# Splitting the chunk loop of a state-space layer into two stages with a spill between them

## The chip, the cores and the metric

One Trainium2 chip, all 8 cores. Each core computes one of 8 batch rows of 2048 tokens with the same weights; the cores don't talk to each other. The time is the device time of the slowest core, in microseconds (us).

## The reference

A layer in three parts, each behind a layer norm and added to its input: a feed-forward product, a state-space (Mamba-2 like) mixer, and the feed-forward product again. The change touches the core of the mixer alone, cut here to what it computes:

```python
# H=128 heads, P=64, G=8 groups, N=128, chunks of CS=128 tokens
Gm   = einsum('bclhn,bcshn->bclsh', C, B)            # scores in a chunk
M    = Gm * exp(segment_sum(A_dt))                   # decay mask
Y_diag = einsum('bclsh,bcshp->bclhp', M, x_dt)
states = einsum('bclhn,bclhp->bchpn', B_decay, x_dt) # of one chunk
states = running sum over chunks, decayed            # state before chunk c
Y_off  = einsum('bclhn,bchpn->bclhp', C, states) * exp(A_cumsum)
y = Y_diag + Y_off + D * x
y = y * rsqrt(mean(y*y) + EPS) * norm_w
y = y * silu(gate)
return y @ out_proj_w.T
```

## The kernel before

Each engine has its own instruction stream, written out by hand, with semaphore counts as waits. Phases follow each other: first feed-forward, layer norm and input projection (which writes `gates` and `xcs` to HBM in bf16), then `emit_phase_c`, then the output projection `phase_d` (which reads `ygs`), then the second feed-forward.

`emit_phase_c` is the mixer's core. A first loop over the 16 chunks (c) computes the decays. The main loop then takes chunk after chunk, and in each:

- Start-up. VectorE scales and scans (`adt_t`, `acs`, `decp`), ScalarE takes `sdf` and `decf`, TensorE transposes them and makes the scores, and VectorE copies (`sdT`, `decayT`, `dtT`, `Gsb`, `BTsb`).
- 16 rounds r of 8 heads. TensorE: `psZ` (C times the old state `STsb`, only for c >= 1), `psL` (log decays), a transpose of x into `psT`, the transpose of `Zs` into `psY`, then `Msb` times `xdt` added to it, then the state product `psSt`. ScalarE: `Lt` and `Lex` from `psL`. VectorE: `Zs`, `xdt`, `xdd`, `Msb`, and, one round late, `rec_yev`: the state update of `Ssb` (f32) and the output `Ybf` (bf16). In chunk 0 there is no state, and a transpose of zeros (`zeroB`) opens `psY` in the place of `Zs`.
- Statistics: 8 times `y2st` on VectorE with a sum on TensorE, then `rrow`, `rrowB`, `RSTD`.
- Transposes of the new state: 8 times `Sbfst` on ScalarE, 8 transposes, and the copy into `STsb` on VectorE.
- Gating, 8 times: ScalarE makes `sgst` (Silu of the gates in `gtb`), VectorE makes `t1st` twice and `ygst`, SyncE writes `ygst` to `ygs` in 8 DMAs of 32 KB. `sgst` and `ygst` have one buffer each, so `t1st` of the next waits for the write of the last.

GpSimd issues the loads in this order: `xcb` of the chunk after next (once the last round of the chunk is done), then four loads of `gtb`, each behind a Silu. All heavy operations sit in helpers, so VectorE and ScalarE operations carry line 46, DMAs line 51, matmuls line 65 and transposes line 72 (`Eng.op`, `Eng.dma`, `MM.mm`, `MM.tr`).

What orders the state against the rounds are these lines of the old TensorE stream:

```python
                if c >= 1:
                    p.wait(S["dve"], M["zsev", c, r])
                    for j in range(4):
                        k = p.mm(psY[r % 2][:, j * 128:(j + 1) * 128],
                                 Zs[r % 2][:, j * 128:(j + 1) * 128],
                                 identF[:], j == 0, False, is_transpose=True,
                                 skip_group_check=True, mark=(j == 3))
```

Of the kernel before, what the change touches and what calls it, by code (L numbers as in the profile page):

```python
# [80 lines left out]
def emit_phase_c(nc, S, Sem, ctx, stk):  # L81
    NT = ctx["NT"]; NCH = ctx["NCH"]
    cons = ctx["cons"]; identF = ctx["identF"]; identB = ctx["identB"]; maskT = ctx["maskT"]
    onesrowB = ctx["onesrowB"]; onecolB = ctx["onecolB"]; iot = ctx["iot"]
    nwTc = ctx["nwTc"]; Dex = ctx["Dex"]; dtv = ctx["dtv"]; Acol = ctx["Acol"]
    gates = ctx["gates"]; xcs = ctx["xcs"]; ygs = ctx["ygs"]; bncA = ctx["bncA"]; bncB = ctx["bncB"]
# [3 lines left out]
    gtb = stk.enter_context(sb("gtb", [128, 16 * 128], BF16))  # L90
# [3 lines left out]
    sdf = stk.enter_context(sb("sdf", [128, CS], F32))  # L94
# [28 lines left out]
    Ssb = stk.enter_context(sb("Ssb", [128, 64 * 128], F32))
    Sbfst = [stk.enter_context(sb("Sbfs0", [128, 1024], BF16))] * 2
    STsb = stk.enter_context(sb("STsb", [128, 64 * 128], BF16))
    Ybf = stk.enter_context(sb("Ybf", [128, 64 * 128], BF16))
    rtmp = stk.enter_context(sb("rtmp", [128, 512], F32))
    dtmp = None
    y2st = [stk.enter_context(sb(f"y2st{i}", [128, 1024], BF16)) for i in range(2)]
    sgst = [stk.enter_context(sb("sgst0", [128, 1024], BF16))] * 2  # L130
    t1st = [stk.enter_context(sb(f"t1st{i}", [128, 1024], BF16)) for i in range(2)]
    ygst = [stk.enter_context(sb("ygst0", [128, 1024], BF16))] * 2
    rrow = stk.enter_context(sb("rrow", [1, 128], F32))
    rrowB = stk.enter_context(sb("rrowB", [1, 128], BF16))
    RSTD = stk.enter_context(sb("RSTD", [128, 128], F32))
# [9 lines left out]
    ldg = Sem(stk, nc, "ldg")  # L145
# [4 lines left out]
    wry = [Sem(stk, nc, f"wry{i}") for i in range(2)]  # L150

    class Marks(dict):
        strict = False
# [4 lines left out]
    M = Marks()

    def pool_stream(p, rec):  # L160
        k = p.op("iota", i2[:], pattern=[[1, 128]], base=0, channel_multiplier=-64)
        if rec: M["i2"] = k
        k = p.dma(xcb[0][:].rearrange("p (a t) -> p a t", a=80), xcs[0].rearrange("a p t -> p a t"), ldc[0])
        if rec: M["ldx", 0] = k
        for c in range(NCH):
            if c + 1 < NCH:
                if c >= 1:
                    p.wait(S["pe"], M["rnd_end", c - 1])
                    p.wait(S["dve"], M["yev", c - 1, 15])
                k = p.dma(xcb[(c + 1) % 2][:].rearrange("p (a t) -> p a t", a=80), xcs[c + 1].rearrange("a p t -> p a t"), ldc[(c + 1) % 2])  # L170
                if rec: M["ldx", c + 1] = k
            for h in range(4):
                if (c, h) != (0, 0):
# [4 lines left out]
                if rec: M["ldg", c, h] = k

    def sync_stream(s, rec):  # L180
# [21 lines left out]
        for c in range(NCH):  # L202
# [9 lines left out]
            for gr in range(8):  # L212
                s.wait(S["dve"], M["yg", c, gr])
                for j in range(8):
                    k = s.dma(ygs[c, gr * 8 + j], ygst[0][:, j * 128:(j + 1) * 128], wry[gr % 2])
# [4 lines left out]
    def pe_stream(p, rec):  # L220
# [9 lines left out]
        for c in range(NCH):  # L230
# [108 lines left out]
            p.wait(S["dve"], M["rec", c, 15])  # L339
            for gr in range(8):  # L340
                p.wait(S["dve"], M["y2", c, gr])
                for j in range(8):
                    k = p.mm(psSt[0][0:1, 0:128], onecolB[:],
                             y2st[0][:, j * 128:(j + 1) * 128],
                             gr == 0 and j == 0, gr == 7 and j == 7, mark=(j == 7))
                if rec: M["stat", c, gr] = k
            p.wait(S["dve"], M["rrowB", c])
            k = p.mm(psSt[0][:, 128:256], onesrowB[0:1, :], rrowB[0:1, :], True, True, mark=True)
            if rec: M["rbc", c] = k
            for sg in range(8):  # L350
                p.wait(S["act"], M["sbf", c, sg])
                if sg >= 1:
                    p.wait(S["dve"], M["stev", c, sg - 1])
                for j in range(8):
                    k = p.tr(psT[0][:, j * 128:(j + 1) * 128],
                             Sbfst[0][:, j * 128:(j + 1) * 128], identB[:], mark=(j == 7))
                if rec: M["str", c, sg] = k

    def dve_stream(d, rec):
# [31 lines left out]
        for c in range(NCH):  # L391
# [11 lines left out]
            d.op("tensor_copy", sdT[:], psSt[0][:, 0:128])  # L403
            d.op("tensor_copy", decayT[:], psSt[0][:, 128:256])
            d.op("tensor_copy", dtT[:], psSt[0][:, 256:384])
            k = d.op("tensor_tensor", ddtT[:], dtT[:], decayT[:], ALU.mult)
# [12 lines left out]
            def rec_yev(r):  # L419
                nonlocal_marker = None  # L420
                d.wait(S["pe"], M["smm", c, r])
                km = d.op("tensor_tensor", rtmp[:].rearrange("p (a b) -> p a b", a=4),
# [6 lines left out]
                d.wait(S["pe"], M["ydiag", c, r])  # L429
                km = d.op("tensor_tensor", rtmp[:].rearrange("p (a b) -> p a b", a=4),  # L430
# [7 lines left out]
            for r in range(16):  # L438
                if c >= 1:
                    d.wait(S["pe"], M["zmm", c, r])  # L440
                    if r >= 1:
                        d.wait(S["pe"], M["ztr", c, r - 1])
# [4 lines left out]
                    if rec: M["zsev", c, r] = k  # L447
# [855 lines left out]
```

How the kernel before makes its waits and increments, by code:

```python
    def wait(self, sem, n):  # L37
        self.e.wait_ge(sem.h, n)
# [1 line left out]
    def op(self, name, *args, dep=True, **kw):  # L40
        if dep is True:
            if self.s.n:
                self.e.wait_ge(self.s.h, self.s.n)
        elif dep is not None and dep > 0:
            self.e.wait_ge(self.s.h, dep)
        inst = getattr(self.e, name)(*args, **kw)
        inst.then_inc(self.s.h, 1)
        return self.s.add(1)
# [1 line left out]
    def dma(self, out, in_, sem, **kw):  # L50
        inst = self.e.dma_start(out=out, in_=in_, **kw)
        inst.then_inc(sem.h, 16)
        return sem.add(16)
# [7 lines left out]
    def wait(self, sem, n):  # L61
        self.e.wait_ge(sem.h, n)
# [1 line left out]
    def mm(self, out, lhsT, rhs, start, stop, mark=False, **kw):  # L64
        inst = self.e.matmul(out, lhsT, rhs, start=start, stop=stop, **kw)
        if mark:
            inst.then_inc(self.s.h, 1)
            return self.s.add(1)
        return None
# [1 line left out]
    def tr(self, out, in_, ident, mark=False):  # L71
        inst = self.e.transpose(out, in_, ident)
        if mark:
            inst.then_inc(self.s.h, 1)
            return self.s.add(1)
        return None
```

## Time and profile before

| what | us |
|---|---|
| median of 5 runs | 13393.86 |
| lowest and highest of the 5 | 12840.42, 14045.81 |
| the profiled execution, own time | 12846.6 |
| its span (slowest core, first to last instruction) | 12845.1 |
| shortest span of the 8 cores | 12777.3 |

The profile is of one execution, on the core with the longest span. Over the span TensorE is busy 72% of the time, VectorE 30%, ScalarE 10% and GpSimd 2%. These shares mix dense projection phases with the phase that is changed; the sections below read that phase by itself.

### The profile page before, as it was taken

How to read it: one execution, taken by the hardware profiler on the slowest of the kernel's cores; microseconds unless marked ns; L12 is line 12 of the kernel's file. 1: busy time of each engine (PE TensorE's matmuls, PEld its weight loads, DVE VectorE, ACT ScalarE, POOL GpSimd, SP SyncE). 2: the span in 40 equal slices, each digit the busy share in tenths (PEclk: the TensorE clock that was granted, in tenths of full speed). 3: DMA queues.
4: the chain of work that ended last, by engine and by line, in shares of the span. 5: the costliest groups of instructions: out<-in, count | busy, mean ns of one | idle time of the engine just before them, and what ended most of it. 6: DMA issues, size and time to landing. Idle time of an engine off the chain costs nothing. (4 is left out here: it accounts for less than half of the span.)

```text
span 12845.1 us, 116610 instructions; the slowest of 8 cores (12777.3 to 12845.1 us)
## 1 busy us (share of the span) xinstructions
PE 9308.3 (72%) x46264; PEld 4510.0 (35%) x46264; DVE 3895.8 (30%) x3963; ACT 1238.7 (10%) x1078; POOL 280.1 (2%) x375
## 2 busy tenths in 40 slices
PE   4899389999999999962342433424328997994799
PEld 1344034444444444431232322323213443441344
DVE  4200510000133333333564655646540000003300
ACT  2000100000000000001222222222210000002000
POOL 0000000000000000000000000000000000000000
PEclk6899599999999999985555555555559998996899
DMA  5444432332332323320111111111125445444443
GB/s 167 141 109 116 174 78 55 59 59 55 58 58 57 58 57 58 59 54 9 40 23 40 26 27 39 23 41 25 28 54 123 111 108 132 115 110 162 137 118 108
DMA packets 751547, 986.36 MB, mean 77 GB/s; under 512 B 639906, under 2 KB 640034, under 8 KB 674850
## 3 DMA queue, kind: packets, MB, share of 16 engines
q0 software_dynamic: 61328, 445.67, 18.2%
q1 hardware_dynamic: 486932, 390.54, 10.0%
q10 hardware_dynamic: 202752, 142.70, 3.4%
q8 instruction: 375, 6.14, 0.2%
q14 instruction: 160, 1.31, 0.0%
HBM read 1120.16 MB, written 211.82 MB: 104 GB/s over the span
## 5 line engine op out<-in xcount | busy, mean ns | idle before, releaser
L65 PE MATMUL psW<-xlnAB,wbp 128*128 128x512 bf16 x18560 | 4008.0, 379 | 182.8 <-DMA wbp<-WinB 182.8
L65 PEld LDWEIGHTS psW<-xlnAB,wbp 128*128 128x128 bf16 x18560 | 1816.5, 98 | 2374.7 <-issue 186.3
L65 PE MATMUL psD<-ygh,wob 128*128 128x512 bf16 x8192 | 1773.2, 380 | 304.4 <-DMA ygh<-ygs 304.4
L65 PEld LDWEIGHTS psD<-ygh,wob 128*128 128x128 bf16 x8192 | 802.6, 98 | 1274.9 <-issue 311.5
L65 PE MATMUL psFfe<-xlnE,sgfe 128*128 128x512 bf16 x4096 | 916.9, 387 | 128.9 <-DVE xlnE L46 112.7
L65 PE MATMUL psFfa<-xlnAB,sgfa 128*128 128x512 bf16 x4096 | 917.4, 387 | 121.8 <-DVE xlnAB L46 103.3
L72 PE MATMUL psSt<-identF,sdf 128*128 128x128 f32 x16 | 7.1, 446 | 1307.6 <-ACT decf L46 1307.6
L46 DVE TENSOR_TENSOR x2t<-psD,xrd 128x1024 f32<-128x1024 f32 x64 | 78.3, 1224 | 1928.6 <-PE psD L65 1928.6
L46 DVE CAST gev<-psW 128x2048 bf16<-128x2048 f32 x64 | 146.7, 2291 | 1635.6 <-PE psW L65 1635.6
L65 PEld LDWEIGHTS psFfe<-xlnE,sgfe 128*128 128x128 bf16 x4096 | 402.4, 99 | 643.8 <-issue 176.3
L65 PEld LDWEIGHTS psFfa<-xlnAB,sgfa 128*128 128x128 bf16 x4096 | 402.6, 99 | 637.0 <-issue 169.8
L46 DVE COPY convraw<-psW 128x2048 f32<-128x2048 f32 x80 | 183.4, 2292 | 1334.4 <-PE psW L65 1334.4
L46 DVE SCALAR_TENSOR_TENSOR convacc<-convraw,cwcol,convacc 128x2048 f32<-128x2048 f32 x240 | 564.3, 2351 | 25.0
L46 ACT ACT_TABLE_LOAD x41 | 52.6, 1283 | 5338.5 <-DMA xfe<-x2s 2023.4
L72 PEld LDWEIGHTS psSt<-identF,sdf 128*128 128x128 f32 x16 | 2.9, 182 | 1311.4 <-issue 1311.4
L46 DVE TENSOR_TENSOR t1st<-Ybf,RSTD 128x1024 bf16<-128x1024 bf16 x128 | 156.8, 1225 | 897.8 <-DMA ygs<-ygst 889.1
L65 PE MATMUL psYc<-Msb,xdt 128*64 128x128 bf16 x2048 | 162.9, 309 | 345.5 <-DVE Msb L46 345.5
L46 ACT ACTIVATE Lt<-psL 128x1024 f32<-128x1024 f32 x256 | 262.3, 1025 | 985.0 <-PE psL L65 985.0
L46 ACT ACTIVATE xev<-convacc,cbcol 128x2048 bf16<-128x2048 f32 x80 | 160.2, 2002 | 2023.2 <-DVE convacc L46 2023.2
L65 PE MATMUL psYc<-identF,Zsb 128*128 128x128 f32 x960 | 260.3, 426 | 101.9 <-DVE Zsb L46 101.7
L46 DVE SCALAR_TENSOR_TENSOR x1tfa<-psFfa,cons,xrfa 128x2048 f32<-128x2048 f32 x32 | 75.2, 2350 | 787.1 <-PE psFfa L65 787.1
L46 DVE SCALAR_TENSOR_TENSOR x1tfe<-psFfe,cons,xrfe 128x2048 f32<-128x2048 f32 x32 | 75.2, 2350 | 786.6 <-PE psFfe L65 786.6
(173 smaller groups left out, 6222.6 us busy)
## 6 DMA issues: line engine op xcount, KB each, us to landing
wbp<-WinB POOLq DMA_DIRECT2D x145, 1024.0 KB, 8.0
wob<-WoutB POOLq DMA_DIRECT2D x64, 2048.0 KB, 15.3
xfa<-x0T SPq DMA_DIRECT2D x64, 1024.0 KB, 4.9
xfe<-x2s SPq DMA_DIRECT2D x64, 1024.0 KB, 5.0
xfb<-x1s SPq DMA_DIRECT2D x48, 1024.0 KB, 5.0
xcs<-xev ACTq DMA_DIRECT2D x1280, 32.0 KB, 1.6
xcb<-xcs POOLq DMA_DIRECT2D x16, 2560.0 KB, 17.8
sgfa<-SgB POOLq DMA_DIRECT2D x32, 1024.0 KB, 11.6
```

Of the source, the lines that this page charges most:

```text
L46: inst = getattr(self.e, name)(*args, **kw)
L65: inst = self.e.matmul(out, lhsT, rhs, start=start, stop=stop, **kw)
L72: inst = self.e.transpose(out, in_, ident)
```

## The change

`emit_phase_c` becomes two functions, each with its own block of streams.

- `emit_phase_ca` runs all 16 chunks without the Z part, statistics, state transposes and gating. `psY` is opened with zeros in every chunk. `Ybf` is now Y_diag plus D times x. GpSimd's queue stores it to the new HBM tensor `ybs`, and the state `Ssb` to `sts` (cast from f32 to bf16 by the DMA), each in 8 pieces a chunk. `sdf`, `sdT` and `ddtT` are gone from this stage.
- `emit_phase_cb` runs the chunks again. Per chunk it loads `ybs`, `sts` and the C part of `xcs`, computes `sdf` anew, transposes the loaded state into `STsb`, and then does 16 rounds of `psZ`, `Zs`, its transpose into `psY`, and an addition of `psY` and the loaded `ybsb` into `Ybf`. Statistics and gating follow as before, with single buffers as before.

The diff, cut to its core (the classes `CntEng` and `Marks` only move to the top of the file):

```diff
@@ emit_phase_ca, pool_stream
+            for q in range(8):
+                if c + 1 < NCH:
+                    p.wait(S["dve"], M["rec", c, 2 * q + 1])
+                    k = p.dma(sts[c + 1][:, q * 1024:(q + 1) * 1024],
+                              Ssb[:, q * 1024:(q + 1) * 1024], stS)
+                    if rec: M["stS", c, q] = k
+                p.wait(S["dve"], M["yev", c, 2 * q + 1])
+                k = p.dma(ybs[c][:, q * 1024:(q + 1) * 1024],
+                          Ybf[:, q * 1024:(q + 1) * 1024], stY)
@@ emit_phase_ca, pe_stream
-                if c >= 1:
-                    if r >= 1:
-                        p.wait(S["dve"], M["zsev", c, r - 1])
...
-                        k = p.mm(psZ[:, j * 128:(j + 1) * 128],
-                                 xcb[c % 2][:, (72 + g) * 128:(73 + g) * 128],
-                                 STsb[:, pp * 128:(pp + 1) * 128],
...
+                for j in range(4):
+                    k = p.mm(psY[r % 2][:, j * 128:(j + 1) * 128], zeroB[:],
+                             identF[:], j == 0, False, is_transpose=True,
+                             skip_group_check=True, mark=(j == 3))
@@ emit_phase_ca, dve_stream, rec_yev
                 d.wait(S["pe"], M["smm", c, r])
+                if r == 0 and c >= 1:
+                    d.wait(stS, M["stStot", c - 1])
...
                 d.wait(S["pe"], M["ydiag", c, r])
+                if r == 0 and c >= 1:
+                    d.wait(stY, M["stYtot", c - 1])
@@ emit_phase_cb, pool_stream
+        for c in range(NCH):
+            p.wait(stY, Mca["stYtot", c])
+            if c >= 2:
+                p.wait(S["dve"], M["ybdone", c - 2])
+            k = p.dma(ybsb[c % 2][:], ybs[c], ldyB[c % 2])
...
+                k = p.dma(stsb[c % 2][:], sts[c], ldsB[c % 2])
...
+                k = p.dma(xcbC[c % 2][:].rearrange("p (a t) -> p a t", a=8),
+                          xcs[c, 72:80].rearrange("a p t -> p a t"), ldcB[c % 2])
...
+            for h in range(4):
+                if (c, h) != (0, 0):
+                    pc, ph = (c, h * 2 - 1) if h >= 1 else (c - 1, 7)
+                    p.wait(S["act"], M["silu", pc, ph])
+                k = p.dma(gtb[:].rearrange("p (a t) -> p a t", a=16),
@@ emit_phase_cb, pe_stream
+            p.wait(S["act"], M["sdfb", c])
...
+            k = p.tr(psN[:, 256:384], sdf[c % 2][:], identF[:], mark=True)
...
+                for sg in range(8):
+                    if sg >= 1:
+                        p.wait(S["dve"], M["stev", c, sg - 1])
...
+                for r in range(16):
+                    p.wait(S["dve"], M["stev", c, r // 2])
+                    if r >= 1:
+                        p.wait(S["dve"], M["zsev", c, r - 1])
...
+                        k = p.mm(psZ[:, j * 128:(j + 1) * 128],
+                                 xcbC[c % 2][:, g * 128:(g + 1) * 128],
+                                 STsb[:, pp * 128:(pp + 1) * 128],
+                                 True, True, mark=(j == 3))
...
+                    p.wait(S["dve"], M["zsev", c, r])
+                    if r >= 2:
+                        p.wait(S["dve"], M["yfin", c, r - 2])
...
+                        k = p.mm(psY[r % 2][:, j * 128:(j + 1) * 128],
+                                 Zs[r % 2][:, j * 128:(j + 1) * 128],
+                                 identF[:], j == 0, j == 3, is_transpose=True,
@@ emit_phase_cb, dve_stream
+                for r in range(16):
+                    d.wait(S["pe"], M["zmm", c, r])
+                    k = d.op("tensor_tensor", Zs[r % 2][:].rearrange("p (a b) -> p a b", a=8),
...
+                    d.wait(S["pe"], M["ztr", c, r])
+                    k = d.op("tensor_tensor", Ybf[:, r * 512:(r + 1) * 512], psY[r % 2][:, :],
+                             ybsb[c % 2][:, r * 512:(r + 1) * 512], ALU.add,
```

Where the instructions stand. TensorE, one round of the main loop before (`psYc` is the program's name for `psY`, `psTc` for `psT`):

```order
L65 MATMUL psZ<-STsb,xcb 128x128 x4
L65 MATMUL psL<-rhs,lhsT 128x128 x8
L72 MATMUL psTc<-identB,xcb 128x128 x4
L65 MATMUL psYc<-identF,Zsb 128x128 x4
L65 MATMUL psYc<-Msb,xdt 64x128 x8
L65 MATMUL psSt<-BTsb,xdd 128x128 x4
```

and one round of the first new stage, in every chunk:

```order
L65 MATMUL psL<-rhs,lhsT 128x128 x8
L72 MATMUL psTc<-identB,xcb 128x128 x4
L65 MATMUL psYc<-identF,zeroB 128x128 x4
L65 MATMUL psYc<-Msb,xdt 64x128 x8
L65 MATMUL psSt<-BTsb,xdd 128x128 x4
```

The psZ matmuls have left the round, and zeros are transposed where Zsb was.

TensorE from the end of one chunk to the beginning of the next, before:

```order
L65 MATMUL psYc<-identF,Zsb 128x128 x4
L65 MATMUL psYc<-Msb,xdt 64x128 x8
L65 MATMUL psSt<-BTsb,xdd 128x128 x4
L65 MATMUL psSt<-y2st,onecolB 1x128 x64
L65 MATMUL psSt<-rrowB,onesrowB 128x128
L72 MATMUL psTc<-identB,Sbfs 128x128 x64
L65 MATMUL psYc<-xcb 128x128 x8
L72 MATMUL psSt<-identF,sdf 128x128
L72 MATMUL psSt<-identF,decf 128x128
```

and in the second new stage (names of this stage end in b, B or C; `psNb` holds sums and small transposes):

```order
L65 MATMUL psZb<-STsbB,xcbC 128x128 x4
L65 MATMUL psYb<-identF,ZsbB 128x128 x4
L65 MATMUL psNb<-y2stB,onecolB 1x128 x64
L65 MATMUL psNb<-rrowBB,onesrowB 128x128
L72 MATMUL psNb<-identF,sdfb 128x128
L72 MATMUL psTb<-identB,stsb 128x128 x64
L65 MATMUL psZb<-STsbB,xcbC 128x128 x4
```

The state transposes stood behind the statistics of their own chunk, ahead of the gating; now they stand behind the transpose of `sdfb` of the chunk that uses them.

VectorE at the same place, from the last `ygst` of a chunk, before:

```order
L46 TENSOR_TENSOR ygst<-t1st,sgst 128x1024
L46 TENSOR_SCALAR adt_t<-dtv,cons 128x128
L46 SCALAR_TENSOR_TENSOR acs<-cons,adt_t 128x128
L46 TENSOR_SCALAR decp<-acs 128x128
L46 COPY sdT<-psSt 128x128
L46 COPY decayT<-psSt 128x128
L46 COPY dtT<-psSt 128x128
L46 TENSOR_TENSOR ddtT<-dtT,decayT 128x128
L46 TENSOR_TENSOR Gsb<-psYc,tril 128x512 x2
L46 COPY BTsb<-psTc 128x1024
L46 TENSOR_TENSOR Zsb<-psZ,sdT 128x512
L46 TENSOR_TENSOR xdt<-psTc,dtT 128x512
```

and in the second new stage:

```order
L46 TENSOR_TENSOR ygstB<-t1stB,sgstB 128x1024
L46 TENSOR_SCALAR adtb<-dtv,cons 128x128
L46 SCALAR_TENSOR_TENSOR acsb<-cons,adtb 128x128
L46 COPY sdTb<-psNb 128x128
L46 COPY STsbB<-psTb 128x1024 x8
L46 TENSOR_TENSOR ZsbB<-psZb,sdTb 128x512
L46 TENSOR_TENSOR YbfB<-psYb,ybsb 128x512
```

The eight `STsbB` copies now stand between the start-up and the Z rounds, and a Z round has two operations on VectorE, each of which waits for TensorE.

## Rows read from the trace of the kernel before

**Rows 1.** Windows view, core 7: a chunk's rounds, then its gating part.

```profile
core 7: us, PE busy (x) PEld busy (x) DVE busy (x) ACT busy (x) POOL busy (x), PEclk, DMA share, GB/s
...
7313.00:7411.00 98.00, 65.42 (x500) 47.01 (x500) 83.49 (x128) 32.42 (x32) 0.00 (x0) 0.50 0.01 2
...
7450.00:7534.00 84.00, 0.00 (x0) 0.00 (x0) 25.33 (x25) 7.39 (x7) 7.88 (x5) 0.50 0.37 78
```

**Rows 2.** Timeline of VectorE, start-up of chunk 6: start, us, operation [idle before <-releaser].

```profile
7303.55 0.69 DVE L46 TENSOR_TENSOR ygst<-t1st,sgst 128x1024 bf16<-128x1024 bf16 x1
...
7308.59 0.29 DVE L46 COPY sdT<-psSt 128x128 f32<-128x128 f32 x1 [3.24 <-PE psSt L72]
```

**Rows 3.** Timeline of all engines, one round of chunk 6.

```profile
7333.09 0.69 DVE L46 TENSOR_TENSOR Msb<-Lex,Gsb 128x1024 bf16<-128x1024 bf16 x1 [0.30 <-ACT Lex L46]
...
7334.50 0.61 PE L65 MATMUL psSt<-BTsb,xdd 128*128 128x128 bf16 x4
...
7334.90 0.63 PE L65 MATMUL psZ<-STsb,xcb 128*128 128x128 bf16 x4
...
7335.47 1.03 PE L65 MATMUL psL<-rhs,lhsT 4*128 4x128 bf16 x8
...
7336.68 0.68 DVE L46 TENSOR_TENSOR Zsb<-psZ,sdT 128x512 f32<-128x512 f32 x1
...
7337.51 1.09 PE L65 MATMUL psYc<-identF,Zsb 128*128 128x128 f32 x4 [0.48 <-DVE Zsb L46]
...
7339.06 0.69 DVE L46 TENSOR_TENSOR Msb<-Lex,Gsb 128x1024 bf16<-128x1024 bf16 x1 [0.30 <-ACT Lex L46]
```

**Rows 4.** Timeline of VectorE, chunk 0 (no state): first scaling, two rounds, first y2st.

```profile
5936.24 0.29 DVE L46 TENSOR_SCALAR adt_t<-dtv,cons 128x128 f32<-128x128 f32 x1
...
5956.38 0.69 DVE L46 TENSOR_TENSOR Msb<-Lex,Gsb 128x1024 bf16<-128x1024 bf16 x1 [0.36 <-ACT Lex L46]
...
5961.93 0.69 DVE L46 TENSOR_TENSOR Msb<-Lex,Gsb 128x1024 bf16<-128x1024 bf16 x1 [0.36 <-ACT Lex L46]
...
6035.19 0.68 DVE L46 TENSOR_TENSOR y2st<-Ybf 128x1024 bf16<-128x1024 bf16 x1
```

**Rows 5.** Timeline of VectorE, chunk 6: statistics, and the first t1st of the gating.

```profile
7411.47 0.68 DVE L46 TENSOR_TENSOR y2st<-Ybf 128x1024 bf16<-128x1024 bf16 x1
7413.49 0.69 DVE L46 TENSOR_TENSOR y2st<-Ybf 128x1024 bf16<-128x1024 bf16 x1 [1.33 <-PE psSt L65]
...
7430.21 0.29 DVE L46 COPY RSTD<-psSt 128x128 f32<-128x128 f32 x1 [0.58 <-PE psSt L65]
...
7450.05 1.23 DVE L46 TENSOR_TENSOR t1st<-Ybf,RSTD 128x1024 bf16<-128x1024 bf16 x1 [0.55 <-ACT sgst L46]
```

**Rows 6.** Timeline of VectorE, gating of chunk 6: waits for the ygst writes.

```profile
7489.53 1.22 DVE L46 TENSOR_TENSOR t1st<-Ybf,RSTD 128x1024 bf16<-128x1024 bf16 x1 [5.00 <-DMA ygs<-ygst]
...
7500.46 1.23 DVE L46 TENSOR_TENSOR t1st<-Ybf,RSTD 128x1024 bf16<-128x1024 bf16 x1 [7.58 <-DMA ygs<-ygst]
...
7519.27 1.22 DVE L46 TENSOR_TENSOR t1st<-Ybf,RSTD 128x1024 bf16<-128x1024 bf16 x1 [15.45 <-DMA ygs<-ygst]
...
7533.07 0.69 DVE L46 TENSOR_TENSOR ygst<-t1st,sgst 128x1024 bf16<-128x1024 bf16 x1
```

**Rows 7.** DMA view (7500 to 7520 us, then whole run); last, the stage's last ygst.

```profile
q0 software_dynamic: 656, 2.62, 59.2%
q1 hardware_dynamic: 1152, 0.26, 8.7%
...
xcb<-xcs POOLq DMA_DIRECT2D x1, 2560.0 KB, 17.7
...
wbp<-WinB POOLq DMA_DIRECT2D x145, 1024.0 KB, 8.0
...
x2s<-x2t ACTq DMA_DIRECT2D x64, 512.0 KB, 15.0
...
9568.47 0.69 DVE L46 TENSOR_TENSOR ygst<-t1st,sgst 128x1024 bf16<-128x1024 bf16 x1
```

More of the change, by code:

```diff
@@ L76, in tr, with __init__, op, dma @@
         return None
[L81 to L86 removed]
+class CntEng:
+    def __init__(self, key, cnt, dmac):
+        self.key = key; self.c = cnt; self.d = dmac
+        class _S:
+            pass
+        self.s = _S()
+        self.s.n = cnt.get(key, 0)
+    def op(self, *a, dep=None, **k):
+        self.c[self.key] += 1
+        self.s.n = self.c[self.key]
+        return self.c[self.key]
+    def dma(self, out, in_, sem, **kw):
+        key = id(sem)
+        self.d[key] = self.d.get(key, sem.n) + 16
+        return self.d[key]
+    def wait(self, *a, **k):
+        pass
+    def mm(self, *a, mark=False, **k):
+        if mark:
+            self.c["pe"] += 1
+            return self.c["pe"]
+        return None
+    def tr(self, *a, mark=False, **k):
+        if mark:
+            self.c["pe"] += 1
+            return self.c["pe"]
+        return None
+class Marks(dict):
+    strict = False
+    def __missing__(self, key):
+        if self.strict:
+            raise KeyError(key)
+        return 0
+def emit_phase_ca(nc, S, Sem, ctx, stk):
+    NT = ctx["NT"]; NCH = ctx["NCH"]
+    cons = ctx["cons"]; identF = ctx["identF"]; identB = ctx["identB"]
+    iot = ctx["iot"]
+    Dex = ctx["Dex"]; dtv = ctx["dtv"]
+    xcs = ctx["xcs"]; bncA = ctx["bncA"]; bncB = ctx["bncB"]
+    ybs = ctx["ybs"]; sts = ctx["sts"]
+    stY = ctx["stY"]; stS = ctx["stS"]
     sb = nc.sbuf_tensor
     xcb = [stk.enter_context(sb(f"xcb{i}", [128, 80 * 128], BF16)) for i in range(2)]
[L90 removed]
     acs = [stk.enter_context(sb(f"acs{i}", [128, CS], F32)) for i in range(2)]
@@ L119, in emit_phase_c @@
     xdd = [stk.enter_context(sb(f"xdd{i}", [128, 512], BF16)) for i in range(2)]
-    Zs = [stk.enter_context(sb(f"Zsb{i}", [128, 512], F32)) for i in range(2)]
     BTsb = stk.enter_context(sb("BTsb", [128, 8 * 128], BF16))
     Gsb = stk.enter_context(sb("Gsb", [128, 8 * 128], BF16))
[L123 to L126, printed above, removed]
+    Ssb = ctx["Ssb"]
+    Ybf = ctx["Ybf"]
     rtmp = stk.enter_context(sb("rtmp", [128, 512], F32))
[L128 to L135, printed above, removed]
     zeroB = stk.enter_context(sb("zeroB", [128, 128], F32))
@@ L338, in pe_stream @@
                 if rec and r == 15: M["rnd_end", c] = k
[L339 to L357, printed above, removed]
     def dve_stream(d, rec):
@@ L402, in dve_stream @@
             d.wait(S["pe"], M["ptr", c])
[L403 to L406, printed above, removed]
+            d.op("tensor_copy", decayT[:], psSt[0][:, 0:128])
+            k = d.op("tensor_copy", dtT[:], psSt[0][:, 128:256])
             if rec: M["ptrev", c] = k
@@ L489, in dve_stream @@
-            d.wait(S["pe"], M["stat", c, 7])
-            d.op("tensor_scalar", rrow[0:1, :], psSt[0][0:1, 0:128], 1.0 / 8192.0, None, ALU.mult)
-            if rec: M["msq", c] = d.s.n
-            d.wait(S["act"], M["rstd", c])
-            k = d.op("tensor_copy", rrowB[0:1, :], rrow[0:1, :])
-            if rec: M["rrowB", c] = k
-            d.wait(S["pe"], M["rbc", c])
-            k = d.op("tensor_copy", RSTD[:], psSt[0][:, 128:256])
-            if rec: M["rstdev", c] = k
-            for sg in range(8):
-                d.wait(S["pe"], M["str", c, sg])
-                k = d.op("tensor_copy", STsb[:, sg * 1024:(sg + 1) * 1024], psT[0][:, :],
-                         dep=None)
-                if rec: M["stev", c, sg] = k
@@ L1211, in build @@
     stkC = ExitStack()
+    SsbCA = stkC.enter_context(nc.sbuf_tensor("SsbCA", [128, 64 * 128], F32))
+    YbfCA = stkC.enter_context(nc.sbuf_tensor("YbfCA", [128, 64 * 128], BF16))
+    stY = Sem(stkC, nc, "stY")
+    stS = Sem(stkC, nc, "stS")
     ctxC = dict(NT=NT, NCH=NCH, cons=cons, identF=identF, identB=identB, maskT=maskT,
                 onesrowB=onesrowB, onecolB=onecolB, iot=iot, nwTc=nwTc, Dex=Dex, dtv=dtv, Acol=cons[:, 4:5],
-                gates=gates, xcs=xcs, ygs=ygs, bncA=bncA, bncB=bncB, Eng=Eng, MM=MM)
-    emit_phase_c(nc, S, Sem, ctxC, stkC)
+                gates=gates, xcs=xcs, ygs=ygs, bncA=bncA, bncB=bncB, ybs=ybs, sts=sts,
+                stY=stY, stS=stS, Ssb=SsbCA, Ybf=YbfCA, Eng=Eng, MM=MM)
+    stkCa = ExitStack()
+    Mca = emit_phase_ca(nc, S, Sem, ctxC, stkCa)
+    stkCa.close()
+    stkCb = ExitStack()
+    emit_phase_cb(nc, S, Sem, ctxC, stkCb, Mca)
+    stkCb.close()
     stkC.close()
```

377 lines of the change are left out of this document (229 added, 148 removed).

## The prediction, made before the changed kernel ran

> **What bounds the kernel now.** I read the windows view first, to see which stage the change touches and how busy it is, then the timeline of VectorE over one chunk, then all engines in one round, and last the transfers of the gating part. The stage between the input projection and the output projection runs from 5936.24 us (first scaling of the main loop, [rows 4]) to 9569.16 us (9568.47 plus 0.69, [rows 7]): 3632.9 us for 16 chunks. One chunk of the middle takes 229.5 us, from the last ygst at 7303.55 [rows 2] to the last one at 7533.07 [rows 6]. The reader is to see that no engine fills it. It is a chain of waits in four pieces: a start-up, 16 rounds, a statistics and transpose part, and a gating part. In the rounds TensorE is busy for 65.42 of 98 us and VectorE for 83.49 [rows 1]; in the gating part TensorE does nothing and VectorE works 25.33 of 84 us [rows 1].
>
> **A round** is a loop over three engines: TensorE makes psL, ScalarE turns it into Lex, VectorE makes Msb from it, TensorE multiplies Msb and then xdd, and only then starts the next psL. In chunk 6 the loop closes in 5.97 us (Msb at 7333.09 and at 7339.06, [rows 3]), and VectorE waits 0.30 us of it for Lex, so it is not the bound by itself. The psZ matmuls stand in this loop, between psSt at 7334.50 and psL at 7335.47 [rows 3]. **The gating part** runs at the pace of the ygst writes, since there is one ygst buffer: 5.00 us of wait with nothing beside the write, 7.58 with a gate load, and 15.45 where the 2560 KB load of xcb runs beside it [rows 6], a load that takes 17.7 us [rows 7].
>
> **The first new stage.** A chunk there has no gating part, no statistics and no state transposes, and a round has zeros in the place of Zsb. The trace has this very chunk: chunk 0 has no state, so it skips psZ and Zsb and uses zeroB. Its rounds close in 5.55 us (5956.38 to 5961.93), and from its first scaling to its y2st it takes 6035.19 - 5936.24 = 98.95 us [rows 4]. Of that goes the handling of sdf: an activation, a transpose, a copy and the product ddtT, some four operations in a chain of about 0.29 us each (the sdT copy, [rows 2]): 1.1 us. So 97.8 us a chunk, and 16 x 97.8 = 1565 us. Zsb leaves VectorE here, which frees 0.68 us a round, but the loop is closed by the handoffs, so only the 0.42 us between 5.97 and 5.55 is got.
>
> The 16 stores a chunk are hidden if my reading holds. VectorE waits for them only at the first state update of the next chunk, and this comes some 14 us after the last store is issued (a start-up, the first round and most of the second). The stores are issued from the queue of GpSimd in the order sts, ybs; the xcb load stands behind the last pair of a chunk and in front of the first pair of the next, 17.7 us, and rounds of 5.55 us leave it room. A casting store from on-chip memory is not in the trace. Its bounds: nothing on the path below, and above the 15.0 us of the 512 KB x2s store beside a weight load [rows 7]. The nearest in kind is the casting load of wbp, 1024 KB in 8.0 us [rows 7]; a store of a quarter of that fits easily in the 11.1 us of two rounds. I take 10 us in all, for rhs and lhsT loads that meet a store. If the cover is gone it is rival two.
>
> **The second new stage** is where the time goes. Everything that stood inside the rounds under other work now stands alone. I follow VectorE from the last ygst of a chunk:
> - From ygst to the sdT copy took 7308.59 - 7303.55 = 5.04 us [rows 2]. The decp step and one activation go (about 0.6 us), and the first eight transposes behind the sdf transpose add about 0.5. First STsb copy: +4.9 us.
> - Eight STsb copies with one psT buffer. It is the shape of the y2st loop, eight 128-column matmuls against one 0.69 us VectorE operation: 0.69 + 1.33 = 2.02 us [rows 5]. Seven of them are 14.2 us, and 0.6 to the first Zsb: +19.7.
> - Sixteen rounds of Zsb, its transposes, and the new addition of ybsb. Zsb takes 0.68 us, its transposes start 0.83 us after Zsb does and take 1.09 [rows 3]; a handoff back of some 0.15; then the addition, which is of the size of the old Ybf one and takes about 0.61 us until the next can start, an operation that waits for nothing starting a little before the end of the one ahead. 0.83 + 1.09 + 0.15 + 0.61 = 2.68 us. The psZ of the next round (0.63 us, [rows 3]) fits beside the addition. 16 x 2.68 = 42.9: +62.6. In the old kernel these two steps cost 0.42 us a round.
> - Statistics to RSTD: 7430.21 - 7411.47 = 18.7 us [rows 5]: +81.4. Before, the state transposes filled the 19.8 us until the first t1st at 7450.05 [rows 5] and hid the first Silu; now it is late by a table load and an activation, less about 0.9 us of head start: 1.6 us, +83.0.
> - Gating: 7533.07 - 7450.05 = 83.0 us [rows 5, 6]. The load of xcb is gone; in its place come 2048 KB of ybs, 2048 KB of sts and 256 KB of xcs, which the queue issues behind the last gate load, some 5 us earlier than xcb was. At the rate of xcb (2560 KB in 17.7 us, rows of 256 bytes) 4352 KB would take 30 us. At that of wbp (8.0 us for 1024 KB written from 2048 KB of f32 read, long rows, [rows 7]) they would take 17. Two of the three loads have long rows, so I take the second, let the load end when xcb's ended, and keep the 15.45 us wait. Bounds: 10.5 us less a chunk (no collision, 15.45 down to 5.00) and 10.5 us more (a second batch of writes caught too).
>
> Sum: 166.0 us a chunk. The first chunk has no Z part: 15 us to begin the stage (the ybs load, 2048 KB, scaled from xcb's 17.7 us), 18.7 + 1.6 + 83.0. Fifteen chunks of 166.0, the last without loads beside it, 10 less. 118 + 2490 - 10 = 2598 us, and 0.7 for the last write.
>
> **Total**: 1565 + 2598 + 1 = 4164 against 3633, so +531, and 10 for collisions: +541 us. The profiled execution took 12846.6 us (span 12845.1), which gives 13388, say 13390. That execution lies with the two shortest of the five runs (12840 and 12849); the median, 13394, belongs to the longer ones of the same program, and my numbers are for executions like the profiled one. A measurement of this kernel tells apart about 2%, 257 us.
>
> The short form: a chunk was 229.5 us and becomes 97.8 + 166.0 = 263.8. What the split takes out of the rounds (6.7 us a chunk) and the transpose loop (3.6 us) is small beside what it exposes (43 us).
>
> **Rivals.**
> 1. The bulk loads hurt more. 4352 KB are 1.7 times what xcb moved, and they begin while an earlier ygst batch is still on its way, so two of the eight batches wait. For it: 7.58 us against 5.00 with a load of 512 KB, 15.45 with 2560 KB [rows 6]: the wait grows with the bytes. Against it: the load has the time of two batches and all of the next chunk's start-up. +10 us x 15: 13540. The Trainium skill, DMA: Bandwidth & Descriptors, section Queues, rings and completion order, says that each DMA engine goes round between the queues a packet at a time; the trace agrees: in the 20 us around the xcb load q0 had 656 packets for 2.62 MB and q1, the writes, 1152 for 0.26 MB [rows 7], and the writes ended with the load. With still larger packets the rule speaks for this rival.
> 2. The stores bind the first stage. If a store took the 15.0 us of x2s [rows 7] for each pair of rounds, a chunk would be 120 us instead of 97.8, 22 x 16 = +355: 13740. Against it: that store ran beside a 2048 KB weight load, and here the queue has 11 us for 512 KB read and as much time again at chunk ends.
> 3. Not slower: TensorE's clock rises. All of the stage ran at 0.50, that is 1.2 GHz, with TensorE busy two thirds of a round [rows 1]. Were 2.4 GHz granted, the matmul pieces on the loops (psSt 0.61, psL 1.03 and psZ 0.63 us, [rows 3]) would halve: some 0.9 us of a first-stage round (256 rounds, 230 us), 0.5 of 240 Z rounds (120), and 0.5 of 256 statistics and transpose steps (110). It decides from about 300 us on; at 460 us, the forecast's +541 is +80: 12930. For it speaks only that the Z loop keeps TensorE at (1.09 + 0.63) of 2.68 us, 64%; but that is no more than the 67% of the old rounds, and these stayed at 0.50. The Trainium skill, TensorE: Matmul & The Clock Gate, Part 1, says that throttled is the default and sustained activity lifts it; no row of this stage shows it lifted.
>
> **How the numbers follow.** Forecast 0.78, rival one 0.10, rival two 0.06, rival three 0.03, and 0.03 for what I have not seen, on either side. The forecast's own spread: Z loop from 2.4 us (no handoffs) to 3.3 (psZ on the path too), -70 to +150; loads -150 to +150; stores 0 to +100. These seldom add up, so 13240 to 13650 for it alone; the range goes up to 13800 to take in rival two. Not faster than before by 2% in any case I can price: 0.02. Within 2%: rival three and the far end of the forecast, 0.06. Slower: 0.92.
>
> **What would show it.** In the new profile: Msb to Msb in the first stage 5.5 us, chunks of 98 us, no VectorE wait on a store; in the second stage Zsb to Zsb 2.7 us, STsb to STsb 2.0, eight t1st waits with one near 15 us, chunks of 166 us; 0.50 as clock throughout. Wrong would be: a DMA as releaser of Ssb or Ybf, two or more t1st waits over 12 us, or chunks of the second stage under 130 us, where the whole argument fails.

## The result, and the profile after

The changed kernel takes 1.038 times the time of the one before (95% interval 1.034 to 1.043): slower, by 434 to 549 us on the profiled execution's 12846.6. Its median over six runs was 13674.57 us, beside 13571.85 over ten runs of the kernel before. In some executions one die or both run at a lower granted clock, which the ratio leaves out and the medians don't, and this falls outside the stage: in the profile after, the spans of the eight cores run from 13405.4 to 14182.2 us and their stages only from 4120.2 to 4136.6, so stages are compared below and not spans. For the kernel after, core 3 is read.

The stage alone, from the first scaling of the main loop to the end of the last ygst: 3629.7 us before on core 3 (5936.46 to 9566.14; 3632.9 on core 7, [rows 4, 7]), and 4134.0 after. That is +501 to +504 us (+497 between the medians of the eight cores, 3628.4 and 4125.6), and lies inside the 434 to 549 of the whole; the projections around the stage are not touched. Timeline of VectorE, core 3, after:

```profile
6040.99 0.29 DVE L46 TENSOR_SCALAR adt_t<-dtv,cons 128x128 f32<-128x128 f32 x1
...
6634.72 0.69 DVE L46 COPY BTsb<-psTc 128x1024 bf16<-128x1024 bf16 x1
...
6732.49 0.69 DVE L46 COPY BTsb<-psTc 128x1024 bf16<-128x1024 bf16 x1
...
6900.31 0.69 DVE L46 TENSOR_TENSOR Msb<-Lex,Gsb 128x1024 bf16<-128x1024 bf16 x1 [0.36 <-ACT Lex L46]
...
6905.86 0.69 DVE L46 TENSOR_TENSOR Msb<-Lex,Gsb 128x1024 bf16<-128x1024 bf16 x1 [0.36 <-ACT Lex L46]
...
7610.80 0.69 DVE L46 TENSOR_TENSOR YbfCA<-psYc,rtmp 128x512 bf16<-128x512 f32 x1
...
7626.81 0.69 DVE L46 TENSOR_TENSOR y2stB<-ybsb 128x1024 bf16<-128x1024 bf16 x1 [6.40 <-DMA ybsb<-ybs]
...
7871.66 1.23 DVE L46 TENSOR_TENSOR t1stB<-YbfB,RSTDB 128x1024 bf16<-128x1024 bf16 x1 [16.41 <-DMA ygs<-ygstB]
...
7880.02 1.23 DVE L46 TENSOR_TENSOR t1stB<-YbfB,RSTDB 128x1024 bf16<-128x1024 bf16 x1 [5.01 <-DMA ygs<-ygstB]
...
7893.92 0.69 DVE L46 TENSOR_TENSOR ygstB<-t1stB,sgstB 128x1024 bf16<-128x1024 bf16 x1
7898.79 0.69 DVE L46 COPY STsbB<-psTb 128x1024 bf16<-128x1024 bf16 x1 [0.49 <-PE psTb L72]
7900.74 0.69 DVE L46 COPY STsbB<-psTb 128x1024 bf16<-128x1024 bf16 x1 [1.26 <-PE psTb L72]
...
7913.07 0.68 DVE L46 TENSOR_TENSOR ZsbB<-psZb,sdTb 128x512 f32<-128x512 f32 x1
...
10174.33 0.69 DVE L46 TENSOR_TENSOR ygstB<-t1stB,sgstB 128x1024 bf16<-128x1024 bf16 x1
```

BTsb is made once a chunk, so 97.8 us between two is a chunk of the first stage; its rounds close in 5.55 us as chunk 0 did [rows 4], with the same 0.36 us wait for Lex. The first stage ends at 7611.49 and the first statistics start 15.3 us later. In the second stage the first STsb copy starts 4.87 us after the last ygst and the first Zsb 14.28 us after that.

One Z round, all engines, core 3, after:

```profile
8244.87 0.68 DVE L46 TENSOR_TENSOR ZsbB<-psZb,sdTb 128x512 f32<-128x512 f32 x1
8245.80 1.08 PE L65 MATMUL psYb<-identF,ZsbB 128*128 128x128 f32 x4 [1.22 <-DVE ZsbB L46]
8246.68 0.63 PE L65 MATMUL psZb<-STsbB,xcbC 128*128 128x128 bf16 x4
8247.07 0.69 DVE L46 TENSOR_TENSOR YbfB<-psYb,ybsb 128x512 bf16<-128x512 f32 x1 [1.51 <-PE psYb L65]
8247.67 0.68 DVE L46 TENSOR_TENSOR ZsbB<-psZb,sdTb 128x512 f32<-128x512 f32 x1
```

The loop is 0.93 (Zsb's start to the start of its transposes) + 1.08 (the transposes) + 0.19 (their end to the addition) + 0.60 (until the next Zsb) = 2.80 us, and psZ does lie beside the addition. Each engine waits for the other in it. The windows of core 3 over the two new stages, a Z part and a gating part read

```profile
core 3: us, PE busy (x) PEld busy (x) DVE busy (x) ACT busy (x) POOL busy (x), PEclk, DMA share, GB/s
6037.00:7610.00 1573.00, 998.21 (x7458) 696.36 (x7458) 1271.95 (x1919) 538.46 (x528) 179.71 (x261) 0.50 0.28 67
7610.00:10176.00 2566.00, 623.01 (x3936) 484.05 (x3936) 910.58 (x1210) 192.73 (x208) 104.62 (x111) 0.50 0.19 53
8077.00:8123.00 46.00, 25.03 (x136) 19.89 (x134) 20.87 (x33) 0.00 (x0) 0.00 (x0) 0.50 0.00 1
8142.00:8222.00 80.00, 0.00 (x0) 0.00 (x0) 23.62 (x24) 8.56 (x9) 6.60 (x7) 0.50 0.37 105
```

The clock is 0.50 in all of them. In the second stage VectorE works 910.58 of 2566 us, where before [rows 1] it was filled to 85% in the rounds. The transfers, over the whole run and core 3 (KB each, median us to landing):

```profile
ybs<-YbfCA POOLq DMA_DIRECT2D x128, 256.0 KB, 2.7
ybsb<-ybs POOLq DMA_DIRECT2D x16, 2048.0 KB, 9.5
...
sts<-SsbCA POOLq DMA_DIRECT2D x120, 256.0 KB, 3.4
stsb<-sts POOLq DMA_DIRECT2D x15, 2048.0 KB, 14.0
```

The casting stores land in 3.4 us, against the 11.1 us that their pair of rounds leaves them.

### The profile page after: what moved, and what is told of

The parts are those of the page before. It is cut to its first block and busy times, and to the rows that moved or that the text cites. A ratio compares the mean times of both kernels' runs of the same rounds, so it can differ in the third digit from the quotient of the medians.

```text
span 14182.2 us, 119518 instructions; the slowest of 8 cores (13405.4 to 14182.2 us)
## 1 busy us (share of the span) xinstructions
PE 10409.0 (73%) x47160; PEld 4889.3 (34%) x47160; DVE 4079.6 (29%) x4211; ACT 1108.1 (8%) x951; POOL 444.9 (3%) x669
## 3 DMA queue, kind: packets, MB, share of 16 engines
q0 software_dynamic: 94512, 579.64, 19.7%
## 5 line engine op out<-in xcount | busy, mean ns | idle before, releaser
L65 PE MATMUL psW<-xlnAB,wbp 128*128 128x512 bf16 x18560 | 4541.9, 414 | 183.0 <-DMA wbp<-WinB 183.0
L65 PEld LDWEIGHTS psW<-xlnAB,wbp 128*128 128x128 bf16 x18560 | 1941.3, 105 | 2784.1 <-issue 1937.6
L65 PE MATMUL psD<-ygh,wob 128*128 128x512 bf16 x8192 | 1898.3, 398 | 302.2 <-DMA ygh<-ygs 302.2
L65 PEld LDWEIGHTS psD<-ygh,wob 128*128 128x128 bf16 x8192 | 831.8, 102 | 1368.4 <-issue 721.4
L65 PE MATMUL psFfa<-xlnAB,sgfa 128*128 128x512 bf16 x4096 | 1102.0, 442 | 129.5 <-DVE xlnAB L46 110.6
L65 PEld LDWEIGHTS psFfa<-xlnAB,sgfa 128*128 128x128 bf16 x4096 | 445.7, 109 | 786.1 <-issue 786.1
L65 PE MATMUL psYb<-identF,ZsbB 128*128 128x128 f32 x960 | 260.8, 427 | 310.2 <-DVE ZsbB L46 310.2
L46 DVE TENSOR_TENSOR t1stB<-YbfB,RSTDB 128x1024 bf16<-128x1024 bf16 x120 | 147.0, 1225 | 809.4 <-DMA ygs<-ygstB 789.1
L65 PE MATMUL psYc<-identF,zeroB 128*128 128x128 f32 x1024 | 277.3, 426 | 70.2 <-DVE YbfCA L46 70.2
```

Of the source, the lines that this page charges most:

```text
L46: inst = getattr(self.e, name)(*args, **kw)
L65: inst = self.e.matmul(out, lhsT, rhs, start=start, stop=stop, **kw)
```

## The experiments

Two theories stood against each other. A: the time went where the forecast put it, from beside other work to a chain of its own, and the stores and loads cost little. B: the spill itself (stores, loads, their collisions) makes a large part of it. All stage times are of one core of the profiled execution, against 3632.9 (before) and 4134.0 (after). The eight cores of one execution differ by 5 to 26 us in the stage, so where a difference is small, that between the medians of the eight cores is given too.

**Z left out, before the split (b_noz) and behind it (a_noz).** In b_noz chunks 1 to 15 open psY with zeros, as chunk 0 does; in a_noz the 16 Z rounds go and y is made from `ybsb`. Both leave Y_off out; the state's transposes stay in both.

```diff
 # b_noz, before: TensorE and VectorE, three places
-                if c >= 1:
+                if False:
 # a_noz, after
-                for r in range(16):
-                    d.wait(S["pe"], M["zmm", c, r])
...
-            Ysrc = Ybf if c >= 1 else ybsb[0]
+            Ysrc = ybsb[c % 2]
```

> The kernel before with its rounds in every chunk as in chunk 0: the psZ matmuls and the Zsb step are left out and zeros are transposed in their place (Y_off is not computed); the state transposes stay. It prices what the Z work cost where it stood. Theory A (the round is a loop TensorE, ScalarE, VectorE, TensorE; only the psZ matmuls lie on it): Msb to Msb falls from 5.97 to 5.54 us, a chunk from 228.7 to about 222, the whole by 15 x 6.9 = 103 us, -0.8%. Rival B (VectorE is the bound of a round, so the whole Zsb step comes off): -0.68 us a round, -163 us. Rival C (the Z work is wholly hidden): 0.

> The changed kernel with the 16 Z rounds of each chunk left out of the second stage (no psZ, Zsb, its transposes, no addition; the loaded ybs goes straight into statistics and gating, so Y_off is missing). State loads and transposes stay. Theory A (the Z rounds stand alone on the path): 16 x 2.80 = 44.9 us off each of 15 chunks, a second-stage chunk of 163.7 becomes 119, the whole about -670 us, that is below the kernel before by about 180. Rival B (the bulk loads and the writes pace the second stage, and the Z rounds partly hide under them): a chunk above 130 us, with longer waits of t1st or a wait for the ybs or sts loads.

Measured: 3529.3 us (-103.6) and 3451.3 us (-682.7); between the medians, -94 and -674. So Z costs 103.6 / 15 = 6.9 us a chunk inside the old rounds (6.2 by the medians) and 45.5 on its own (44.9), 38.6 more. Fifteen times that is 579 us, more than the whole of the +501. What gives the other 78 us back was not tried apart. By the rows it is the gating, some 3 us a chunk shorter, and the state transposes: before, 19.8 us lay between RSTD and the first t1st [rows 5], and now 1.6 us lie there, while the STsb copies take 14.3. A round of b_noz (VectorE, core 0) closes in 5.54 us, near the 5.55 of chunk 0 [rows 4]:

```profile
7321.32 0.69 DVE L46 TENSOR_TENSOR Msb<-Lex,Gsb 128x1024 bf16<-128x1024 bf16 x1 [0.36 <-ACT Lex L46]
...
7326.86 0.69 DVE L46 TENSOR_TENSOR Msb<-Lex,Gsb 128x1024 bf16<-128x1024 bf16 x1 [0.36 <-ACT Lex L46]
```

VectorE of a_noz, core 2, one chunk from ygst to ygst, 117.2 us, the long wait still in it:

```profile
8451.93 0.69 DVE L46 TENSOR_TENSOR ygstB<-t1stB,sgstB 128x1024 bf16<-128x1024 bf16 x1
...
8546.80 1.23 DVE L46 TENSOR_TENSOR t1stB<-ybsb,RSTDB 128x1024 bf16<-128x1024 bf16 x1 [13.19 <-DMA ygs<-ygstB]
...
8569.12 0.69 DVE L46 TENSOR_TENSOR ygstB<-t1stB,sgstB 128x1024 bf16<-128x1024 bf16 x1
```

**The bulk loads left out (a_noload).** From the third chunk on, `ybs` and `sts` are not loaded, and the data of early chunks stand in for them.

```diff
-            k = p.dma(ybsb[c % 2][:], ybs[c], ldyB[c % 2])
+            if c < 2:
+                k = p.dma(ybsb[c % 2][:], ybs[c], ldyB[c % 2])
```

> The changed kernel, where the second stage loads ybs and sts for the first chunks only and then works on what lies in the two buffers (values of later chunks are wrong, the work is the same); 4096 of 4352 KB of bulk load a chunk are gone, xcs and gates stay. Theory A (the bulk loads cost one long wait of about 14.5 us in the place of 5): that wait falls to 5 to 7.8, a chunk from 163.7 to about 155, the whole about -110 to -130 us. Rival B (the loads burden more than one wait, or memory traffic slows everything): more than -15 us a chunk, -225 and beyond. Rival C (the long wait has another cause): 0.

Measured: 4045.3 us (-88.7; -78 between the medians), 5 to 6 us a chunk. Theory A had expected 110 to 130, so the loads cost less than it said. The long wait falls to 8.22 us (VectorE, core 0):

```profile
8546.87 1.23 DVE L46 TENSOR_TENSOR t1stB<-YbfB,RSTDB 128x1024 bf16<-128x1024 bf16 x1 [8.22 <-DMA ygs<-ygstB]
```

The gate load and the 256 KB of C remain beside that write, so it does not fall to 5.00. B would have needed more than 225 us here.

**The stores left out (a_nostore).** Only the first two chunks are stored; later ones are computed in the second stage from these.

```diff
-            for q in range(8):
+            for q in range(8 if c < 2 else 0):
```

> The changed kernel with the stores of the first stage issued in its first two chunks only (the second stage loads the same bytes, from the chunks that were stored). Theory A (the stores are hidden behind the rounds): first-stage chunks stay at 98.1 us on average and rounds at 5.54, the whole 0 to -10 us. Rival B (stores hold the rounds through rhs and lhsT loads, through GpSimd's port, or through VectorE's waits at chunk starts): first-stage chunks of 96 us or less and -30 us or more in all.

Measured: 4132.5 us (-1.5; +2 between the medians). Two chunks of the first stage are 97.71 and 98.41 us where the same two of the kernel after are 97.77 and 98.48. The stores cost nothing that can be told from the spread between cores, and B falls: by these two runs the spill's loads and stores together make under 90 of the 501 us.

**The Z loop packed (a_zpipe).** psZ gets a second buffer, and both streams do the next round's psZ and Zsb before this round's transposes and addition.

```diff
-                    if r >= 1:
-                        p.wait(S["dve"], M["zsev", c, r - 1])
+                    if r >= 2:
+                        p.wait(S["dve"], M["zsev", c, r - 2])
...
+                zsev(0)
+                for r in range(16):
+                    if r + 1 < 16:
+                        zsev(r + 1)
                     d.wait(S["pe"], M["ztr", c, r])
```

> The changed kernel with the Z rounds of the second stage overlapped: two psZ buffers, TensorE issues the psZ matmuls of round r+1 ahead of the transposes of round r, VectorE does Zsb of r+1 ahead of the addition of r. The work is the same. Theory A (a Z round is a chain of handoffs, Zsb, transposes, addition, each waiting for the last): the round falls from 2.80 us to TensorE's own 1.5 to 1.7, 240 rounds, the whole by 260 to 310 us. Rival B (TensorE or VectorE is full in a Z round, the time is work): 2.5 us or more, less than 75 us gained.

Measured: 3762.7 us (-371; -352 between the medians), with Z rounds of 1.20 us: more than the 260 to 310 that A allowed. The windows of core 4 in one Z part and its timeline show why:

```profile
core 4: us, PE busy (x) PEld busy (x) DVE busy (x) ACT busy (x) POOL busy (x), PEclk, DMA share, GB/s
8333.00:8346.00 13.00, 8.43 (x63) 6.94 (x62) 6.30 (x10) 0.00 (x0) 0.00 (x0) 0.50 0.00 1
8347.00:8363.00 16.00, 10.80 (x100) 8.50 (x97) 15.44 (x26) 0.00 (x0) 0.00 (x0) 1.00 0.00 1
```

```profile
8344.90 0.68 DVE L46 TENSOR_TENSOR ZsbB<-psZb,sdTb 128x512 f32<-128x512 f32 x1
...
8345.84 1.09 PE L65 MATMUL psYb<-identF,ZsbB 128*128 128x128 f32 x4
8346.25 0.68 DVE L46 TENSOR_TENSOR ZsbB<-psZb,sdTb 128x512 f32<-128x512 f32 x1
...
8351.03 0.63 PE L65 MATMUL psYb<-identF,ZsbB 128*128 128x128 f32 x4 [0.34 <-DVE ZsbB L46]
8351.29 0.68 DVE L46 TENSOR_TENSOR ZsbB<-psZb,sdTb 128x512 f32<-128x512 f32 x1
8351.49 0.39 PE L65 MATMUL psZb<-STsbB,xcbC 128*128 128x128 bf16 x4
8351.89 0.68 DVE L46 TENSOR_TENSOR YbfB<-psYb,ybsb 128x512 bf16<-128x512 f32 x1
8352.49 0.68 DVE L46 TENSOR_TENSOR ZsbB<-psZb,sdTb 128x512 f32<-128x512 f32 x1
```

Two things add up. The packing comes first: at a granted clock of 0.50 (1.2 GHz) a packed round already closes in 1.35 us (Zsb at 8344.90 and at 8346.25), under the 1.5 to 1.7 expected as TensorE's own time. The transposes (1.09 us) and psZ (0.63) don't add up to 1.72, since their rows overlap, as psZ at 8246.68 starts 0.20 us before the transposes of 8245.80 end in the kernel after. Then the clock rises to 1.00 (2.4 GHz); the transposes take 0.63 us and psZ 0.39, and two VectorE operations at 0.60 each set 1.20. From the first to the last Zsb of a chunk it is 18.5 to 19.2 us. Fifteen rounds at the 1.35 to 1.45 us of those ahead of the rise would take 20.3 to 21.8, so by this estimate the clock gives some 20 to 45 us of the 352 and the packing the rest. The Trainium skill, TensorE: Matmul & The Clock Gate, Part 1, says that activity releases the throttle; this loop agrees (0.50, then 1.00), and the stages of the two kernels, at 0.50 all through, show no release.

**What paces the gating of the kernel before (b_yg2, b_gate2).** A side question: the split kept the single `ygst` buffer. b_yg2 gives `ygst` two buffers in the kernel before the split (and `t1st` and `y2st` one each in exchange); b_gate2 also two to `sgst`, with gate loads of half the size, and moves both waits down to the ygst product.

```diff
-    ygst = [stk.enter_context(sb("ygst0", [128, 1024], BF16))] * 2
+    ygst = [stk.enter_context(sb(f"ygst{i}", [128, 1024], BF16)) for i in range(2)]
```

> The kernel before, unsplit, with two ygst buffers (the second from a y2st buffer that nothing used, one t1st buffer in the place of two), so that a write has one more step of gating to land. It asks what part of the gating part of both kernels is the wait for that write. Theory A (it is nearly all): gating steps at the pace of Silu, t1st, t1st, ygst in a row, about 4.7 us, or of a gate load where one is due (some 7 us); the gating part falls from 83.7 to 45 to 55 us, the whole by 450 to 600 us. Rival B (DMA throughput is the limit): under 200 us.

> The kernel before, unsplit, with two buffers each of ygst and sgst, and the two halves of gtb loaded apart, in the same memory. Theory A: a gating step takes what VectorE (3.3 us) or SyncE's eight DMA issues (3.6 us) take, the gating part 30 to 42 us with one xcb load beside it, the whole 12050 to 12250 us, ratio to before 0.94 to 0.955, which beats both kernels without any split. Rival B (DMA throughput is the limit): ratio above 0.98.

Measured: 3135.2 us (-498) and 2943.4 us (-690), both as theory A expected. Two rows of b_gate2, VectorE, core 2, tell the rest:

```profile
7565.89 0.69 DVE L46 TENSOR_TENSOR ygst<-t1st,sgst 128x1024 bf16<-128x1024 bf16 x1 [0.37 <-DMA ygs<-ygst]
...
7582.27 0.69 DVE L46 TENSOR_TENSOR ygst<-t1st,sgst 128x1024 bf16<-128x1024 bf16 x1 [13.03 <-DMA ygs<-ygst]
```

The xcb load is issued at 7562.02, and the write batch that meets it costs 13.03 us once a chunk.

**The best of each (a_best, b_best, a_best2).** b_best is b_gate2 with the xcb load moved from behind the last gate load to the end of the rounds, where no small writes are on their way. a_best is a_zpipe with the gate buffers of b_gate2 and the bulk loads issued at the end of the gating ahead, where its last writes are still on their way; a_best2 is a_best once more, beside b_best.

```diff
 # b_best, GpSimd
+                if gr == 1 and c + 2 < NCH:
+                    p.wait(S["pe"], M["rnd_end", c])
+                    p.wait(S["dve"], M["yev", c, 15])
+                    k = p.dma(xcb[c % 2][:].rearrange("p (a t) -> p a t", a=80), xcs[c + 2].rearrange("a p t -> p a t"), ldc[c % 2])
```

> The split with its exposures mended: Z rounds overlapped as above, gating with two buffers as above, and the loads of ybs, sts and xcs for the next chunk issued at the end of the gating instead of in it. Theory A: second-stage chunks of 98 to 112 us (19.1 + 16 x 1.65 + 20.3 + 30 to 42), first-stage chunks unchanged at 98.1, the whole 12350 to 12600 us, ratio 0.96 to 0.98: faster than before, slower than the mended unsplit kernel by about what the split exposes. If the split itself had some other cost (the block change, memory traffic), it would not get under 12750.

> The kernel before, unsplit, with the gating buffers doubled as in b_gate2, and the xcb load of the chunk after next issued right after the rounds, so that it runs beside statistics and state transposes (39 us with no transfer) and not beside the writes. Theory A (the one long wait left, 13.03 us for a write beside that load, is the load): chunks fall from 186 to the 173.8 us of the last two chunks of b_gate2, the stage from 2943 to about 2780 us, ratio to before 0.93 to 0.94. Rival B (the wait moves to the next transfer beside it): chunks above 180 us.

> The mended split again, the same kernel as a_best, timed on the same chip as b_best, since the first timing had no undisturbed runs of before beside it. Theory A: ratio to before 0.955 to 0.965, stage 3091 us, slower than b_best by about 300 us.

Measured: 3091.0, 2790.3 and 3097.4 us; the shortest run of a_best, 12330.28, is a little under its expected 12350 to 12600. VectorE of a_best (core 0) keeps one long wait, that of b_best (core 3) none; between the two rows of each lies a chunk, 98.9 us of the second stage and 174.1 us of the whole:

```profile
8178.77 0.69 DVE L46 TENSOR_TENSOR ygstB<-t1stB,sgstB 128x1024 bf16<-128x1024 bf16 x1 [12.01 <-DMA ygs<-ygstB]
...
8277.65 0.69 DVE L46 TENSOR_TENSOR ygstB<-t1stB,sgstB 128x1024 bf16<-128x1024 bf16 x1 [11.78 <-DMA ygs<-ygstB]
```

```profile
7161.43 0.69 DVE L46 TENSOR_TENSOR ygst<-t1st,sgst 128x1024 bf16<-128x1024 bf16 x1 [0.47 <-DMA ygs<-ygst]
...
7335.54 0.69 DVE L46 TENSOR_TENSOR ygst<-t1st,sgst 128x1024 bf16<-128x1024 bf16 x1 [0.40 <-DMA ygs<-ygst]
```

With these remedies the unsplit kernel's stage is 307 us shorter than the split one's (3097.4 - 2790.3), although only the split one has its Z loop packed. But only b_best has its bulk load moved clear of the writes. Moving it took the unsplit stage from 2943.4 to 2790.3, 153 us, and a_best keeps a wait of some 12 us in 13 of its 16 chunks, some 150 us in all. With such a wait in both kernels, a_best2 against b_gate2, the split one is 154 us longer. A split kernel with its loads moved was not run. The shortest whole runs were 12022.87 us for b_best and 12309.75 for a_best2, against 12837.88 for the kernel before in another set and 13082.36 in their own. No interval is given for b_best against the kernel before; the 843 us in the stage and the 815 against the other set agree.

## Why the prediction was right or wrong

- *The first new stage*, chunks of 97.8: mean 98.1, 1570.5 us for 1565. Right, by chunk 0 as a model. The 10 us for collisions did not show: the stage is only 5.5 us over its sum.
- *The 16 stores are hidden*: right, -1.5 us without them; rival two did not happen. The casting store, which I could only bound, took 3.4 us.
- *First STsb copy +4.9, copies 2.02 apart, first Zsb +19.7*: 4.87, 1.95 and 19.15.
- *Z round 2.68*: 2.80. From Zsb's start to that of its transposes it was 0.93 instead of the 0.83 of the old round, and the handoff back 0.19 instead of 0.15. Z rounds are 44.8 us a chunk for 42.9. The claim beneath, that Z cost 0.42 us a round before, is shown by b_noz: its rounds close in 5.54 us for 5.97, and its stage is shorter by 94 to 104 us, 0.39 to 0.43 a round.
- *Statistics 18.7, then 1.6*: 18.4 and 1.64.
- *Gating 83.0*: 78.0 to 81.4 in the chunks between the first and the last, 79.4 in the mean, and the one term whose mechanism was partly off. The last of the bulk loads landed 15.6 us after the first was issued, not 17, and they caught the sixth t1st of the chunk and not the seventh, in the place of a 7.58 us wait and not of a 5.00 us one. So the collision cost 5 to 6 us a chunk (a_noload), and not the 10.5 that I had priced. Rival one, two batches caught, did not happen, though the packets were larger: 400 on q0 for 4.46 MB in the 20 us around the loads, against 656 for 2.62 [rows 7].
- *Second-stage chunk 166.0*: 163.7. *Block start 15*: 15.3. Sum: +501 for the forecast's +531 and 10. That it came within 40 us is in part luck: the Z loop was priced some 28 us too low, and the gating some 50 us too high.
- *Clock 0.50 throughout*: right for this kernel, so rival three did not happen. My ground, the busy share, was weak, as a_zpipe shows: ahead of the rise TensorE is busy 8.43 of 13 us there, 65%, no more than the 67% of the old rounds. The price was off too: at the high clock the transposes went from 1.09 to 0.63 us and psZ from 0.63 to 0.39, a factor of 1.6 to 1.7, where the rival halves them; and its 0.5 us of 256 steps is 128 us and not 110.

The mechanism, the verdict and the ratio (forecast 13388 / 12846.6 = 1.042, measured 1.038) held. The number 13390 did not: it means no change against the median of before on record, 13393.86, while the text forecasts slower with a chance of 0.92. The step that failed is the base, "my numbers are for executions like the profiled one". The profiled execution lay 547 us under the median, as much as the effect itself, so the forecast added a change to one base and is compared with another. On its own base it is near: the two shortest runs of the changed kernel, 13327.68 and 13344.36, lie 62 and 46 us under 13390, and the +501 measured on 12846.6 is a ratio of 1.039. From the median of before, the forecast ratio gives 13394 x 1.042 = 13956, above the stated range. That the measured median, 13674.57, lies between 13390 and 13956, and inside the range, says only that medians of this kernel shift: before was 13571.85 over ten runs.

## What to carry to other kernels

Work inside a loop that is bound by handoffs is nearly free, and the same work in a loop of its own pays for every handoff: 6 to 7 against 45 us a chunk here. Before a stage is split, ask which single buffer paces it, since a second `ygst` and `sgst` and a load moved away from the small writes gave 843 us of the stage where the split took 501. A change must be added to the same base that the result is compared with.

## What had not been expected of the hardware

- TensorE's clock rose to 2.4 GHz in the packed Z loop of a_zpipe (a granted clock of 1.00 from 8347 to 8363 us), where VectorE is busy 15.44 of 16 us and TensorE 10.80. The four f32 transposes took 0.63 us in place of 1.09, the four psZ matmuls 0.39 in place of 0.63. The old rounds, with TensorE busy 65.42 of 98 us [rows 1], stayed at 0.50; what tells the two loops apart stays open.
- A batch of small writes beside a bulk load lands near the end of the load: 13.03 us of wait beside the xcb load in b_gate2 (over at 7582.27, where the load landed at 7579.7), 0.40 to 0.47 in b_best where the load was moved. The load took 17.9 us in b_gate2 and 17.7 in b_best.
- A store that casts f32 to bf16 on its way costs little more than a plain one of the same 256 KB written: 3.4 against 2.7 us.
